# Running the quantized second FFN of the first two blocks as one stage, and moving a store queue and the mixes

### What does this kernel compute?

```python
# x: (8, 4096, 1024); a layer norm without gain is _layernorm
xn = _ln(x, ln1_g, ln1_b); xp = shift(xn)              # shift by one position
k = (xn*mix_k + xp*(1-mix_k)) @ Wk; v = ... @ Wv; r = sigmoid(... @ Wr)
wkv = scan over positions: a = ew*a + exp(k)*v; b = ew*b + exp(k); a/(b+1e-8)
x1 = x + (r * wkv) @ Wo
yn = _ln(x1, ln2_g, ln2_b); yp = shift(yn)
kk = square(relu((0.5*yn + 0.5*yp) @ Wfk))             # 1024 -> 4096, first FFN
x = _layernorm(x + x1 + sigmoid(yn @ Wfr) * (kk @ Wfv))
# second FFN: 8-bit weights held as int32, a scale per 128 rows and column
w1 = (q1 - 128) * s1;  w2 = (q2 - 128) * s2            # 1024x4096, 4096x1024
h = _ln(x, ln_gamma, ln_beta)
x = _layernorm(x + x + 0.5 * (silu(h @ w1 + b1) @ w2 + b2))
```

### Which lines change?

One joint stage pair for the second FFN of blocks 0 and 1.

Stages 2 and 3 hold the second FFN of blocks 0 and 1 together, each with one half of the 4096 hidden units: 16 tiles, each used for both blocks and then freed. The half results are added up in `rr` (block 0) and `acc[1]` (block 1); block 0's output is stored from `rr` in stage 4. In the first half, tiles 0 to 3 are used for block 0 (units 0 to 7) before block 1 (units 8 to 15). The scaling of the 32 tiles is spread over both stages, and no scaled tile is loaded back before stage (2,1). Block 2's receptance gate of the first FFN moves to stage 4, and its Tanh evictions wait for block 0's output store. ScalarE issues the store of block 0's first 16 key tiles, after the second up unit of each. From block 3 on, scale, shift and mixes come two up units later (for block 3 later still).

```diff
...
-        p.update(bn=[0, 1, 2, 3], rs=5, z=[6, 6, 7, 7], za=[7, 7, 8, 8], tr=11,
-                 mix=[11 + 5 * n // 6 for n in range(24)],
+        p.update(bn=[0, 1, 2, 3], rs=5, z=[6, 6, 7, 7], za=[7, 7, 8, 8], tr=13,
+                 mix=[13 + 3 * n // 4 for n in range(24)],
                  r=[48] * 4 + [67, 69, 71, 72], t=[64, 64, 65, 66, 68, 70, 72, 73])
+    if b == 3:
+        ku = [34, 35, 37, 38, 40, 41, 43, 47]
+        p.update(za=[14, 14, 15, 15], tr=18, mix=[18 + 2 * n // 3 for n in range(24)], k=ku,
+                 v=[u + 1 for u in ku])
...
+JOINT_UP = [[(t, blk, mm) for t0, t1, nb in ((0, 4, 0), (0, 4, 1)) for t in range(t0, t1)
+             for blk in (nb,) for mm in range(2)]
+            + [(t, blk, mm) for t in range(4, 8) for blk in range(2) for mm in range(2)],
+            [(t, blk, mm) for t in range(8) for blk in range(2) for mm in range(2)]]
...
+def joint_steps(h):
+    at = [[] for _ in range(48)]
+    first = {2: 0, 3: 2, 4: 6, 5: 10, 6: 16, 7: 20} if h == 0 else {2: 2, 3: 6, 4: 10, 5: 14,
+                                                                    6: 18, 7: 22}
...
+            elif i < 12:
+                unit = 24 + 2 * (i - 8) + u // 2
+            else:
+                unit = (33, 36, 40, 41, 43, 45)[i - 12] + (u // 2)
+            at[unit].append((s, u))
+    return at
...
+def freed_at(h, unit):
+    if unit < 32:
+        return [t for t in range(8) if JOINT_LAST[h][t] == unit]
+    g, q = divmod(unit - 32, 4)
+    return [8 + 4 * (g // 2) + q] if g % 2 else []
...
+            def joint_down(pos, g, q, j):
+                h, hf, blk = pos - 2, g // 2, g % 2
+                tile = weights(pos, 8 + 4 * hf + q)
+                pe.wait_ge(a_up, 32 * pos + 32)
+                if q == 0 and g:
+                    before = 16 * h + 4 * (g - 1) + j + 1
+                    pe.wait_ge(v_acD if h else v_jz, before - 16 * h)
+                for u in range(4):
+                    m = 16 * blk + 4 * q + u
+                    ins = pe.matmul(ps[j][:], hid[:, 512 * m + 128 * j:512 * m + 128 * (j + 1)],
+                                    tile[:, 512 * u:512 * (u + 1)],
+                                    start=(q == 0 and u == 0), stop=(q == 3 and u == 3))
+                if q == 3:
+                    ins.then_inc(p_jd, 1)
+                elif blk and j == TT - 1:
+                    ins.then_inc(p_jq, 1)
+
+            def joint_stage(pos):
+                steps = JOINT_STEPS[pos - 2]
+                for unit in range(32):
+                    joint_up(pos, unit)
+                    for s, u in steps[unit]:
+                        scale(s, u)
+                    rows.to(pos, unit)
+                for unit in range(32, 48):
+                    g, q = divmod(unit - 32, 4)
+                    n = len(steps[unit])
+                    for j in range(TT):
+                        joint_down(pos, g, q, j)
+                        for s, u in steps[unit][n * j // 4:n * (j + 1) // 4]:
+                            scale(s, u)
+                    rows.to(pos, unit)
+                rows.to(pos, 48)
...
+                    if b == 2:
+                        act.wait_ge(out_d[0][j], 16)
                     act.activation(out=half(rr[j], hf), in_=ps[banks[b, 40 + i][0]][:],
                                    func=AF.Tanh).then_inc(a_fr, 1)
...
+                        if pos == 0 and m % 2:
+                            n = fseq(0, m // 2)
+                            act.wait_ge(ring[n][1], ring[n][2])
+                            act.dma_start(out=sff[0][0][m // 2],
+                                          in_=wF[n % NF][:]).then_inc(stF[n % NF], 16)
...
+                    if pos == POS[2, 0] and m == 1:
+                        for j in range(TT):
+                            store_out(0, j)
...
```

More of the change, by code:

```diff
@@ L28 @@
 APRE = 3
-FALL = FPRE + 32 * 2 * NB
+FALL = FPRE + 32 * (2 * NB - 1)
 KU = [32, 33, 35, 36, 38, 40, 41, 43]
@@ L88, in plan_of @@
         p.update(k=ku, v=[u + 1 for u in ku], bn=[2, 3, 4, 5], rs=9, z=[10] * 4, za=[11] * 4, tr=14,
+                 fr=[197 + i for i in range(8)],
                  mix=[14 + 3 * n // 4 for n in range(16)] + [70 + c for c in range(8)],
@@ L99, with joint, fplace @@
 PLAN = [plan_of(b) for b in range(NB)]
+def joint(pos):
+    return pos in (2, 3)
 def fseq(pos, t):
-    return FPRE + 32 * pos + t
+    if pos < 3:
+        return FPRE + 32 * pos + t
+    return FPRE + (80 if pos == 3 else 32 * (pos - 1)) + t
+def fplace(n):
+    k = n - FPRE
+    if k < 64:
+        return divmod(k, 32)
+    if k < 96:
+        return 2 + (k - 64) // 16, k % 16
+    return k // 32 + 1, k % 32
+JOINT_UP = [[(t, blk, mm) for t0, t1, nb in ((0, 4, 0), (0, 4, 1)) for t in range(t0, t1)
+             for blk in (nb,) for mm in range(2)]
+            + [(t, blk, mm) for t in range(4, 8) for blk in range(2) for mm in range(2)],
+            [(t, blk, mm) for t in range(8) for blk in range(2) for mm in range(2)]]
@@ new lines, with joint_tile @@
+JOINT_LAST = [[max(o for o in range(32) if JOINT_UP[h][o][0] == t) for t in range(8)]
+              for h in range(2)]
+def joint_tile(s):
+    h, i = divmod(s, 16)
+    return 8 * h + i if i < 8 else 16 + 8 * ((i - 8) // 4) + 4 * h + i % 4
+JOINT_SEQ = {joint_tile(s): s for s in range(32)}
+def joint_steps(h):
+    at = [[] for _ in range(48)]
+    first = {2: 0, 3: 2, 4: 6, 5: 10, 6: 16, 7: 20} if h == 0 else {2: 2, 3: 6, 4: 10, 5: 14,
+                                                                    6: 18, 7: 22}
+    for i in range(2, 18):
+        s = 16 * h + i
+        if s >= 32:
+            continue
+        for u in range(4):
+            if i < 8:
+                pair = (h == 0 and i < 4) or (h == 1 and i == 7)
+                unit = first[i] + (u // 2 if pair else u)
+            elif i < 12:
[4 more added lines that the diff above has]
+    return at
@@ new lines, with stored_at, cast_here, stored_here @@
+JOINT_STEPS = [joint_steps(h) for h in range(2)]
+def stored_at(h, unit):
+    done = [s for s, u in JOINT_STEPS[h][unit] if u == 3]
+    return ([0, 1] if h == 0 and unit == 0 else []) + done
+def freed_at(h, unit):
[3 more added lines that the diff above has]
+    return [8 + 4 * (g // 2) + q] if g % 2 else []
+def cast_here(n):
+    pos, t = fplace(n)
+    return n < FPRE or pos in (0, 2, 3) or (pos == 1 and t >= 16)
+def stored_here(n):
+    pos, t = fplace(n)
+    return n < FPRE or (pos == 0 and t < 16) or (pos == 1 and t >= 16) or joint(pos)
@@ L106, in aseq, with stage_count @@
 def aseq(b, i):
     return APRE + 20 * (b - 1) + i
[L110 to L117, removed]
+def stage_count(pos):
+    return pos if pos < 2 else pos - 2
 def mix_count(b, s, c):
@@ L209, in build_program @@
         a_lnD, a_rsD = sem("a_lnD"), sem("a_rsD")
+        p_jq, p_jd, v_jz = sem("p_jq"), sem("p_jd"), sem("v_jz")
         a_lnC, a_rsC, a_evC = sem("a_lnC"), sem("a_rsC"), sem("a_evC")
@@ L286, in freed_f @@
                 return p_fr, 4 if n == 6 else 8
-            pos, t = divmod(n - FPRE, 32)
+            pos, t = fplace(n)
+            if joint(pos):
+                if t < 8:
+                    return p_up, 32 * pos + JOINT_LAST[pos - 2][t] + 1
+                hf, q = divmod(t - 8, 4)
+                h = pos - 2
+                return (p_jd, 16 * h + 8 * hf + 8) if q == 3 else (p_jq, 6 * h + 3 * hf + q + 1)
             if t < 16:
@@ L290, in freed_f @@
             hf, q = divmod(t - 16, 8)
-            return (p_dn, 8 * pos + 4 * hf + 4) if q == 7 else (p_q, 14 * pos + 7 * hf + q + 1)
+            i = stage_count(pos)
+            return (p_dn, 8 * i + 4 * hf + 4) if q == 7 else (p_q, 14 * i + 7 * hf + q + 1)
         def freed_a(n):
@@ L329, in build_program @@
             for i in order:
-                k = 4 + (i % 2 if b == 2 and 20 <= i < 28 else i % 4)
+                k = 4 + (i % 2 if b == 2 and 20 <= i < 36 else i % 4)
                 if b == 0 and (20 <= i < 24 or 28 <= i < 32):
@@ L357, in turned_part, with joint_acc, result, norm_d @@
             return (d_trL if part else d_trC), (32 if part else 64 * b + 32), 256 * part, 256
+        def joint_acc(blk, j, hf):
+            return half(acc[1][j] if blk else rr[j], hf)
+        def result(b, j):
+            return acc[b % 2][j] if b else rr[j]
+        def norm_d(b):
+            return "C" if b == 1 else "D"
         def up_bank(pos, m):
@@ L476, in weights @@
                 tile, ld, n = ring_f(fseq(pos, t))
-                if pos == POS[0, 1]:
-                    pe.wait_ge(v_dq, 4 * t + 4)
+                if joint(pos):
+                    pe.wait_ge(v_dq, 4 * (16 * (pos - 2) + t) + 4)
                 else:
@@ L500, in up @@
                         pe.wait_ge(v_TB, 8 * b + 8)
[L501 to L504, removed]
+                    if m == 0 and w == 1:
                         if k in TURN_ACT:
@@ L557, in down, with joint_up @@
                     ins.then_inc(p_q, 1)
-            def scale(t, u):
```

(151 more changed lines are left out.)

22 lines of the change are left out of this document (7 added, 15 removed).

### Where does the old version spend its time?

One profiled execution on the slowest core, in us unless ns is written; L12 is line 12 of the kernel. 1 busy time (PEld: TensorE's weight loads), 2 busy tenths in 40 slices (PEclk: granted clock), 3 DMA queues, 4 the chain that ended last, 5 costly groups with the idle time before them and its releaser, 6 DMA issues.

```text
span 2493.3 us, 36991 instructions; the slowest of 8 cores (2472.5 to 2493.3 us)
## 1 busy us (share of the span) xinstructions
PE 2390.5 (96%) x11072; PEld 1081.8 (43%) x11072; DVE 1227.1 (49%) x2195; ACT 822.9 (33%) x1334; POOL 205.5 (8%) x168
## 2 busy tenths in 40 slices
PE   5789999789999999999999999999999999999998
PEld 2334434334444444444444444444444444444454
DVE  6867665566433664346633655326543466333212
ACT  5354153141221614234241523216142252413041
POOL 1210210121010001100011001100011000110010
PEclk9999999899999999999999999999999999999999
DMA  9999678999755645565546645556455655455453
GB/s 181 255 223 226 160 186 194 190 221 224 233 171 193 191 137 183 177 205 173 170 139 205 210 148 173 170 188 197 143 169 167 204 194 163 151 161 178 136 177 127
DMA packets 203720, 454.72 MB, mean 182 GB/s; under 512 B 98128, under 2 KB 98128, under 8 KB 203536
## 3 DMA queue, kind: packets, MB, share of 16 engines
q1 hardware_dynamic: 189136, 399.93, 50.8%
q0 software_dynamic: 14400, 52.44, 13.4%
HBM read 422.94 MB, written 60.82 MB: 194 GB/s over the span
## 4 chain that ended last, share of the span: by engine, by line
PE 78%; DMA 9%; DVE 5%; SPq 3%; issue 2%; ACT 2%; POOL 0%; DVEq 0%; ACTq 0%; POOLq 0%
PE ps L551 33%; PE ps L510 26%; PE ps L453 4%; PE ps L435 4%; PE ps L428 4%; PE ps L470 4%; PE ps L391 3%; SPq L1365 2%; DMA wF<-wo 1%; DMA s_fr<-wF 1%; DMA wF<-wfk 1%; PE ps L569 1%; DVE bsA L831 1%; DMA TC<-z 1%; DMA TA<-z 1%
## 5 line engine op out<-in xcount | busy, mean ns | idle before, releaser
L551 PE MATMUL ps<-wF,hid 128*128 128x512 bf16 x4096 | 919.7, 380 | 11.9 <-DMA wF<-wfv 10.3
L551 PEld LDWEIGHTS ps<-wF,hid 128*128 128x128 bf16 x4096 | 400.8, 98 | 499.0 <-issue 19.0
L510 PE MATMUL ps<-TB,wF 128*128 128x512 bf16 x2048 | 457.4, 382 | 17.3 <-DMA wF<-wfk 8.9
L510 PE MATMUL ps<-TC,wF 128*128 128x512 bf16 x1984 | 446.2, 381 | 4.3 <-ACT hid L798 3.7
L510 PEld LDWEIGHTS ps<-TB,wF 128*128 128x128 bf16 x2048 | 200.8, 98 | 264.5 <-issue 28.0
L510 PEld LDWEIGHTS ps<-TC,wF 128*128 128x128 bf16 x1984 | 194.6, 98 | 241.5 <-issue 11.7
L800 ACT ACTIVATE hid<-ps,vec 128x512 bf16<-128x512 f32 x256 | 175.4, 690 | 340.6 <-PE ps L510 340.4
L1112 DVE SCALAR_TENSOR_TENSOR acc<-acc,ps 128x512 f32<-128x512 f32 x64 | 43.7, 687 | 358.1 <-PE ps L551 358.1
L798 ACT ACTIVATE hid<-ps 128x512 bf16<-128x512 f32 x256 | 151.8, 594 | 190.1 <-PE ps L510 188.9
L1269 POOL TENSOR_TENSOR acc<-acc,b2q 128x1024 f32<-128x1024 f32 x32 | 75.5, 2358 | 1377.3 <-ACT acc L769 1377.3
L1165 DVE TENSOR_TENSOR hid<-hid 128x512 bf16<-128x512 bf16 x256 | 108.2, 428 | 110.9 <-ACT hid L798 110.8
(11 more groups left out here) (120 smaller groups left out, 1856.8 us busy)
## 6 DMA issues: line engine op xcount, KB each, us to landing
wF<-s_w SPq DMA_DIRECT2D x224, 512.0 KB, 3.9
wF<-s_fk SPq DMA_DIRECT2D x112, 512.0 KB, 5.0
wF<-s_fv SPq DMA_DIRECT2D x96, 512.0 KB, 3.5
wA<-s_kv SPq DMA_DIRECT2D x56, 512.0 KB, 4.5
x<-xcore SPq DMA_DIRECT2D x32, 512.0 KB, 7.4
wF<-wfv POOLq DMA_DIRECT2D x32, 512.0 KB, 9.1
wF<-q POOLq DMA_DIRECT2D x32, 512.0 KB, 10.8
s_w<-wF SPq DMA_DIRECT2D x32, 512.0 KB, 8.8
```

Source lines behind the costliest of these rows:

```text
L510: ins = pe.matmul(up_bank(pos, m)[:], tile[:, o:o + 128], src[:, 512 * k:512 * (k + 1)], start=(i == 0), stop=(i == KT - 1))
L551: ins = pe.matmul(ps[j][:], hid[:, 512 * m + 128 * j:512 * m + 128 * (j + 1)], tile[:, 512 * u:512 * (u + 1)], start=(m == 0), stop=(m == 31))
```

### What were the times without the change?

| | before |
|---|---|
| median of 3 runs | 2495.38 us (2494.91 to 2571.08) |
| the profiled execution's own time | 2494.88 us |
| its span on the slowest core | 2493.3 us |
| TensorE busy (matmul) | 2390.5 us, 96%, 11072 instructions |
| VectorE busy | 1227.1 us, 49% |
| ScalarE busy | 822.9 us, 33% |
| GpSimd busy | 205.5 us, 8% |
| read from HBM, written | 422.94 MB, 60.82 MB |

### Faster or slower?

New time over old: 1.0016, so close to no change.

The changed kernel takes 2501.66 us (median of 20 runs, 2495.65 to 2903.57) against 2496.86 us for the kernel before, run beside it. The ratio is 1.0016, with a 95% interval of 1.0009 to 1.0023: slower by about 4 us. Ratios here leave out runs that were disturbed by a lower clock of one die, and medians do not, so the two need not match. The profiled execution has a span of 2496.9 us and read 406.16 MB instead of 422.94 MB.

A forecast was written before the change was run, and what follows sets the result against it. The prediction took TensorE to bound the kernel, so that only its starved time could be won: 9 + 1 + 2 + 3 - 2 = 13 us off 2495, or 2482 us, range 2462 to 2495.

The forecast's parts named there:

- The charge against the change: Second FFN's weight ring: a load behind a freed tile has 10.3 us, just under its 10.8 us; 2 us charged.
- the whole forecast gain: Whole kernel: savings less the charge for late loads, 13 us off 2495 us.
- TensorE bounds the kernel, 0.215 us per matmul: Whole kernel: 512-column matmuls take 0.215 us running freely, so only the time in which TensorE starves can be won.
- About 9 us back: Second FFN's scaling, 510 to 655 us: spreading casts and stores and dropping 32 reloads relieves the DMA engines; about 9 us.
- At most 1 us from the value tiles ahead of the joint stages: First FFN's value tiles, 460 to 510 us: they wait for their own casts, whose loads stay; 1 us at most.
- 2 us from the other store queue: Block 0's key tiles, 8.9 us of waits: another queue moves no fewer bytes, so a gain of 2 us.
- 3 us from the later mixes: Steady stages: TensorE waits 3.7 us for ScalarE's evictions; later mixes may save 3 us.
- 2 us for casts exposed by six slots: Second FFN's six-slot ring: tiles are held for both blocks, so loads may come late; a loss of 2 us.
- 20 us if it went badly: Exposed casts at some eight tiles, 2 us each, and block 2's gate waiting for block 0's store: 20 us together.
- the sum of 13 us: Whole kernel: 9 + 1 + 2 + 3 - 2 = 13 us off 2495 us.

### Why was the prediction wrong?

**Main cause.** The joint stages put VectorE on TensorE's path while it also has block 2's attention to do, and VectorE takes its work in program order. In the kernel before, only the third stage was scaled, and VectorE's other work there held TensorE up for 4.8 us; the fourth loaded finished weights, and block 2's root, normal and turn steps ran there at no cost: TensorE was busy for all of 655 to 770 us. Now scaling goes on through the fourth stage, from two PSUM banks, behind those steps. TensorE waited 4.6 us at one scaling matmul, 2.4 us at the next handover of the accumulators and 3.9 us at two handovers of the first joint stage, and at the granted clock of 0.66 behind the first it did 30 matmuls in 10 us instead of 48. With those steps and what follows on them moved 4 to 11 units later, the two stages fell from 295.1 to 283.6 us and the kernel from 1.0016 to 0.9966 of the time before. With only the four evictions of a down group put ahead of the other VectorE work, they fell to 288.7 us; with both, to 279.5 us, and the kernel to 0.9949. That VectorE sits behind a step is seen in the trace (713.04 to 719.62 us of normalization between two scalings). The Trainium skill, "PSUM — Partial Sum Buffer", section "Engine vs sequencer instructions", says that the queues of ScalarE, VectorE and GpSimd are strict first-in, first-out; the trace agrees, by an idle 5.31 us in front of one gate while a finished accumulator waited.

**The step that failed.** The charge against the change was worked out for transfers alone, 2 us for casts that come late; the term for VectorE was missing, so it was put at nothing without a reason. On the profiled core the waits for VectorE came to 13.0 us, as large as the whole forecast gain, and no wait for such a cast is in the trace.

**TensorE bounds the kernel, 0.215 us per matmul: right.** It was the wrong place to stop. The prediction listed what starved TensorE before the change, and never asked what would have to arrive in time after it.

**"About 9 us back", since TensorE starves for transfers in the third stage: half of it was a misreading.** The prediction took all 9.4 us of idling from 510 to 655 us for the transfers', from a DMA share of 0.98. In that kernel's list of waits 4.6 of them trace back to a cast on the profiled core and 4.8 to VectorE's order, and VectorE's scaling heads the list with 12.0 us: the resource that then failed was named there. The spreading itself did what was expected of it. The DMA engines' share fell from 0.98 to 0.59, a cast from 10.8 to 6.6 us, and no wait for the second FFN's casts was left. With the normalization later and the evictions first the two stages need 279.5 us against 286.9 for the same work, 7.4 us won; how much of that is the transfers' and how much VectorE's was not separated. As changed they need 295.1: this gain and 8.2 us more went into waits for VectorE and the slow clock behind them.

**At most 1 us from the value tiles ahead of the joint stages: not contradicted.** Their waits went from 10.3 to 8.3 us on the profiled core, but the median of the eight cores is 8.6 before and 8.8 after; the third stage began 1.7 us earlier, while in four kernels with the same first stages or nearly so it began 0.5 us earlier to 5.3 us later than in the kernel before. That is scatter.

**2 us from the other store queue: no gain shows.** The waits for the key tiles were 8.9 us before and 9.0 after on the profiled core (median of the eight cores 7.2 and 4.9). With the store queue and the later mixes alone, that median was 6.4 and the second stage began 0.3 us later.

**3 us from the later mixes: too small.** With the store queue and the mixes alone the kernel is 1.0 us behind at stage (2,0) and 7.1 us ahead at the end of the profiled executions, and over all runs the span of its median core is 7.5 us shorter, so the mixes are worth 7 to 8 us. The waits for ScalarE that were read off the kernel before (3.7 us) were those of one group of matmuls; from 790 us on they came to 8.3 us on that core, and with the later mixes none is left. Of this the changed kernel kept 2.0 us, from (2,1) to the end; in stage (2,0) it lost 2.0 us beyond the 13.8 us of matmuls moved there. Which part of that is the gate and which block 3's own later schedule was not tried.

**2 us for casts exposed by six slots, 20 us if it went badly: the wrong danger.** The loads landed in time. The waits for VectorE come to 4.6 + 3.9 + 2.4 + 2.1 = 13.0 us on the profiled core, and the slow matmuls behind them come on top. Without them the sum of 13 us would nearly have come out, by luck: with the normalization later and the evictions first, the median core's span is 10.7 us shorter than in the kernel before, but 7.5 of that come with the store queue and the mixes alone, forecast at 2 + 3, and about 3 from the joint stages, forecast at 9 - 2.

### What carries over to other kernels?

Read the list of waits, and what each releaser itself waited for, before a transfer share: here half the idling next to a DMA share of 0.98 was VectorE's. When work is stretched over a longer time to relieve one resource, list what its engine already does in that stretch, in program order: steps that cost nothing while no one waited for the engine become waits as soon as TensorE needs each of its results within two buffers. Put the evictions of accumulators ahead of work that waits for matmuls that come later, and put long chains of small operations where no result is due. Compare stages with moved work taken off: the two stages looked 5.6 us faster here and were 8.2 us slower for the same matmuls.

### What did the runs show of the hardware that was not expected?

Two waits of TensorE were paid more than once. After 4.6 us of idling the granted clock was 0.66 over 720 to 730 us; after a 2.4 us wait that followed, eight matmuls took 3.40 us, 0.425 each, against 0.215 at full clock, which is the lower level of 1.2 GHz. Another wait of 2.4 us, at the first handover of the first joint stage, cost nothing more: the granted clock was 1.00 over 580 to 590 us, and the eight matmuls behind it took 1.89 us. What set these two apart was not tried. The Trainium skill, "TensorE: Matmul & The Clock Gate", section "Wait — 56ns, not 53.3ns?", gives 426.7 ns and 215.7 ns from start to start for 512 columns at the two levels; the trace agrees, with 0.426 to 0.427 and 0.215 to 0.216 us from start to start.

Asking for the 32 casts and stores over two stages instead of one shortened each by more than a third: casts from 10.8 to 6.6 us, stores of the scaled tiles from 8.8 to 4.7 us. A transfer's time under load is not a property of the transfer, so the prediction, which set a load of 10.8 us against the 10.3 us that three down steps leave it, used a duration that the change itself removed.
